# Shifted biases transposed at slots 3 and 4 of a unit, the reciprocal of the denominator behind them

### What is the reference?

```python
x = x + attention(layernorm(x))        # 4 images of 32 x 32 tokens, 384 channels, 12 heads of 32
x = x + experts(layernorm(x))          # one shared and three routed experts, top 2
...
q, k, v = heads(x @ Wq + bq), heads(x @ Wk + bk), heads(x @ Wv + bv)
attn = einsum('bqd,bkd->bqk', q, k) / sqrt(HD)
rel_bias_h = einsum('bhwc,hkc->bhwk', rq, Rh)      # relative position, rows
rel_bias_w = einsum('bhwc,wkc->bhwk', rq, Rw)      # and columns
attn = softmax(attn + rel_bias_h[..., :, None] + rel_bias_w[..., None, :])
out = einsum('bqk,bkd->bqd', attn, v) @ Wp + bp
```

### Which lines change?

`bt` moves from slots 0 and 1 to slots 3 and 4. The reciprocal of the denominator leaves the step `den` (VectorE, slot 2) and becomes the first part of `evac`, which moves from slot 2 to slot 5. `onsplit` moves from slot 7 to slot 9, and the key and value products each one slot later.

```diff
-KEYS_AT, V_AT, QUERIES_AT, PROJ_AT = (3, 10), (7, 10), 17, 13
+KEYS_AT, V_AT, QUERIES_AT, PROJ_AT = (4, 11), (8, 11), 17, 13
...
-BT_AT = 0
+BT_AT = 3
...
         if u:
-            at[LAG] += [("take", u - 1), ("den", u - 1), ("evac", u - 1)]
-            at[LAG + 5] += [("onsplit", u - 1)]
+            at[LAG] += [("take", u - 1), ("den", u - 1)]
+            at[BT_AT + 2] += [("evac", u - 1)]
+            at[BT_AT + 6] += [("onsplit", u - 1)]
...
-                    elif s[0] == "den":
-                        evacuated(ve, r, s)
-                        nc.vector.reciprocal(den, den).then_inc(inverted, 1)
                     elif s[0] == "evac":
                         u = s[1]
+                        evacuated(ve, r, ("den", u))
+                        nc.vector.reciprocal(den, den).then_inc(inverted, 1)
                         ve.wait_ge(inverted, r * BUNITS + u + 1)
                         ve.wait_ge(o_taken, r * BUNITS + u + 2)
                         nc.vector.tensor_tensor(on[:, :], on[:, :], den, ALU.mult).then_inc(normalised, 1)
```

### What did one profiled run look like?

One profiled execution on the slowest core, in us unless ns is written; L12 is line 12 of the kernel. 1 busy time (PEld: TensorE's weight loads), 2 busy tenths in 40 slices (PEclk: granted clock), 3 DMA queues, 4 the chain that ended last, 5 costly groups with the idle time before them and its releaser, 6 DMA issues. The chain is left out here.

```text
span 2852.5 us, 37836 instructions
## 1 busy us (share of the span) xinstructions
PE 2532.8 (89%) x12303; PEld 1870.3 (66%) x12303; DVE 1417.5 (50%) x2137; ACT 1041.8 (37%) x1763; POOL 1062.3 (37%) x701
## 2 busy tenths in 40 slices
PE   1699899899988998998957999999998999999997
PEld 1455555555545555555535888778886888878886
DVE  4466666567645765666643433443324433334334
ACT  1144454544444454545523222222222222232222
POOL 1066556656654655665542222222111222211222
PEclk9699999999989999999977999999999999999999
DMA  5333323332243333333332111041002111021110
GB/s 161 71 87 87 85 61 89 94 84 69 67 113 66 70 87 77 103 86 75 72 102 103 50 50 50 1 144 47 28 27 96 50 51 50 1 100 45 50 50 23
DMA packets 227800, 201.23 MB, mean 71 GB/s; under 512 B 118904, under 2 KB 194952, under 8 KB 225928
## 3 DMA queue, kind: packets, MB, share of 16 engines
q1 hardware_dynamic: 227592, 198.64, 26.0%
HBM read 119.68 MB, written 38.60 MB: 55 GB/s over the span
## 5 line engine op out<-in xcount | busy, mean ns | idle before, releaser
L521 POOL TENSOR_TENSOR psum_acc<-psum_acc,PT 128x512 f32<-128x512 f32 x480 | 610.8, 1286 | 184.3 <-ACT PT L597 179.1
L673 DVE TENSOR_REDUCE nm<-bank 128x1 f32<-128x512 f32 x800 | 539.2, 688 | 168.3 <-PE bank L790 165.1
L984 POOL TENSOR_TENSOR ws_lo<-raw,ws_hi 128x2304 fp32r<-128x2304 f32 x51 | 268.6, 5295 | 930.6 <-ACT ws_hi L1008 930.6
L597 ACT ACTIVATE PT<-bank 128x512 f32<-128x512 f32 x768 | 444.2, 597 | 462.6 <-PE bank L806 455.6
L1185 PE MATMUL bank<-hT_hi,ws_hi 128*128 128x512 f32 x1152 | 451.7, 392 | 5.7 <-issue 4.3
L1185 PE MATMUL bank<-hT_hi,ws_lo 128*128 128x512 f32 x1152 | 452.8, 393 | 0.0
L1185 PE MATMUL bank<-hT_lo,ws_hi 128*128 128x512 f32 x1152 | 452.7, 393 | 0.0
L1142 DVE TENSOR_TENSOR hid<-bank,hid 128x512 f32<-128x512 f32 x192 | 132.3, 689 | 537.2 <-PE bank L1185 537.2
L790 PE MATMUL bank<-K,Q 128*128 128x512 f32 x800 | 338.0, 433 | 8.3 <-DVE nm L673 2.2
L805 PE MATMUL bank<-Q,K 128*128 128x512 f32 x768 | 328.5, 428 | 18.0 <-DMA Q<-nmT 15.1
L806 PE MATMUL bank<-Q,K 128*128 128x512 f32 x768 | 309.6, 403 | 0.0
(11 more groups left out here) (130 smaller groups left out, 3205.6 us busy)
## 6 DMA issues: line engine op xcount, KB each, us to landing
raw<-in_gate SPq DMA_DIRECT2D x17, 1152.0 KB, 5.3
raw<-in_up SPq DMA_DIRECT2D x17, 1152.0 KB, 5.4
raw<-in_down SPq DMA_DIRECT2D x17, 1152.0 KB, 5.7
K<-staging SPq DMA_DIRECT2D x52, 256.0 KB, 4.3
g_dram<-spare SPq DMA_DIRECT2D x104, 128.0 KB
spare<-g_dram SPq DMA_DIRECT2D x52, 256.0 KB, 4.3
Q<-staging SPq DMA_DIRECT2D x100, 128.0 KB, 2.4
w_hi<-w_split SPq DMA_DIRECT2D x42, 192.0 KB, 3.2
```

Source lines behind the costliest of these rows:

```text
L521: nc.gpsimd.tensor_tensor(psum_acc[:, j, :], slot(s[1] - 1) if kt == 1 else psum_acc[:, j, :], slot(s[1]), ALU.add).then_inc(sum_done, 1)
L597: nc.scalar.activation(PT[:, n % PT_BUFS, :], st_ps[n % ST_BANKS][:, :], ACT.Exp).then_inc(exp_done, 1)
L673: nc.vector.tensor_reduce(nm[:, i % 2, i // 2:i // 2 + 1], mx_ps[i % 2][:, :], AX.X, ALU.max, negate=True).then_inc(mx_done, 1)
L984: nc.gpsimd.tensor_tensor(ws_lo[:, c, m, :], raw[:, m, :], ws_hi[:, c, m, :].bitcast(F32), ALU.subtract).then_inc(ws_ready, 1)
```

### What were the times without the change?

| | |
|---|---|
| median of 3 runs | 2853.36 us (2851.98 to 2855.78) |
| profiled execution | 2854.32 us, span 2852.5 us |
| busy, share of the span: TensorE, VectorE, ScalarE, GpSimd | 89%, 50%, 37%, 37% |
| mean granted TensorE clock | 0.946 |

### What did the forecast say?

TensorE was taken to set the pace at the head of 24 attention units: 130 us of bias wait removed, 90 us of new waits added, about 45 us gained, giving 2808 us, range 2760 to 2843 us.

### Did it help?

Run time went up by 0.99%.

The changed kernel took 2881.74 us in the median (2878.13 to 2887.52, 4 runs) against 2854.01 us before: ratio 1.0099, 95% interval 1.0081 to 1.0118. It is 28 us slower, where 45 us less were forecast.

What follows compares the result with a forecast made beforehand.

Steps and rivals of the forecast that it cites:

- The wait for the shifted biases costs 130 us and vanishes.: Head of each of 24 attention units: TensorE's wait loses about 5.5 us per unit, some 130 us, and should vanish.
- The slow matmuls behind the wait are part of its cost.: Head of each unit: after idling, the first score matmul took 0.78 us against 0.39 later; estimated 2 us more per unit.
- The reciprocal comes late for the maxima, 2 to 3 us per unit.: Slot 9: reciprocal and multiplication follow both bias subtractions on VectorE, delaying its first maximum; TensorE stalls 2 to 3 us.
- The key product waits 2.4 us for the first transpose's bank, in half of the units.: Slot 4, units with a key product: its first part needs the bank ScalarE and VectorE must clear, about 2.4 us.
- The two waits cost 90 us, so 45 remain.: All 24 units: both new waits cost some 3.7 us per unit, 90 us, against 130 removed; about 45 us remain gained.
- The strongest way to end slower: both stalls as long as the old wait, 2878 us.: Unit heads: TensorE also slow after each stall; two such heads in half the units cost some 25 us more than now.

### Why was the prediction wrong?

The main cause of the slower kernel is a part of the change that the prediction left out of its sum: the key and value products, moved one slot later. (An attention unit has 32 slots; even units carry the key products, odd ones the value products, each in two halves.) With the second products (and the first value product) put back to their old slots and all else as changed, the kernel took 2844.94 us in place of 2881.74: 37 us, more than the whole loss of 28. With the transposes at their old place, moving the products cost 28 us as well (2853.88 to 2882.30). The later reciprocal, multiplication and split by themselves cost nothing (2853.88 us, ratio 1.0006, interval 0.9990 to 1.0022).

- *The wait for the shifted biases costs 130 us and vanishes.* Right. TensorE's wait went from 90.0 us in 23 to a single one of 11.4 us ahead of the first unit. Slots 0 to 2 of all units shrank by 145.2 us; the two transposes that left them take 0.36 us each from start to start, 17 us in all, which leaves 128.
- *The slow matmuls behind the wait are part of its cost.* Right. In the kernel before the granted clock was 0.50 in the 5 us behind a wait of 3.97 us (the level of 1.2 GHz) and 1.00 in the next 5; in the changed kernel it was 1.00 through the same head. The Trainium skill, "TensorE: Matmul & The Clock Gate", Part 1, says that the clock is gated to half after idleness and released by activity. These stretches agree (0.50 and 1.00).
- *The reciprocal comes late for the maxima, 2 to 3 us per unit.* Right in mechanism, too large on the mean: at slot 9, TensorE waited 2.4 us in each odd unit and up to 1.75 us in half of the even ones, 37.9 us in 18 waits or 1.6 us per unit; slots 8 and 9 took 46.7 us more. With the reciprocal alone put ahead of the subtractions the kernel fell by 29 us. But the reason given was loose: the reciprocal stood behind both subtractions on VectorE before, too. What moved is its start, from when TensorE was at slot 3 or 4 to when it was at slot 5 or 6 (even units) or 8 (odd ones). Its length, 3.35 us against 0.69 us for a reduction of as many elements, makes it the piece to move; the Trainium skill, "VectorE: DVE Perf Modes", section "First, the fixed hardware budget", says that the reciprocal runs as a repeated division step, and the two durations agree with a long instruction.
- *The key product waits 2.4 us for the first transpose's bank, in half of the units.* Right: the wait was 2.5 us (32.0 us in 13), and with that product one slot later, alone, 29 us came back, as forecast. Slots 3 to 7 grew by 82.1 us all the same, 65 without the 17 us of transposes. Two things were not counted: TensorE ran slowly behind this wait, too (granted clock 0.58 in the 4 us behind one of 2.58 us), and in the four units with token transposes a third wait of up to 3.2 us followed.
- *The two waits cost 90 us, so 45 remain.* This is the step that failed, in two terms of the sum. The larger is one that it did not hold: the products' move was taken for free, with nothing past slot 9, and it costs 28 to 37 us by the two pairs of kernels above; the trace shows 44.2 us more there (38.4 in slots 10 to 16, 5.8 behind). The other is the size of the stalls. Without the second products' move, the transposes' move earned only 9 us in place of 45 (2853.88 to 2844.94, with the first key product a slot later among it): slots 3 to 9 then took 131 us more than before, 114 without the transposes, where 90 were forecast, for the reasons just named.
- *The strongest way to end slower: both stalls as long as the old wait, 2878 us.* That this is near the measured 2881.74 us is luck. The stalls were shorter than the old wait (2.4 and 2.5 us against 3.5), and the loss came from the products, which it does not name. Nor does its 25 us follow from its own figures: a second stall of 5.5 us in 12 units would be 66 us.

What the products' move costs is partly seen as waits, with a cause of its own in each kind of unit. In the odd units the trace names 10.4 us in 12 waits for the copied values' bank: the projection's first tile now comes ahead of the product's last piece, and the two banks that they share are dealt out by that order. The Trainium skill, "Perfetto Trace Analysis", section "Matmuls", asks that independent groups rotate through banks so that one's evacuation overlaps the next one's matmuls; the 0.85 us wait, which appears with the order alone, agrees.

In the even units 7.0 us in 16 waits are for the maxima's banks at slots 15 and 21. Of these, the 12 at slot 15 come, by the trace, from the copy of the second keys, whose second part VectorE did before while TensorE multiplied with the values (the eight matmuls of L817) and now does just ahead of the next maxima. With the second products back both kinds of wait are gone.

The rest has no line among the waits: with the transposes at their old place, moving the products made slots 13 and 15 of even units longer by 8.3 and 9.0 us in all, and slot 10, which lost a piece, gave back only 3.9. Some of the time added in slots 10 to 16 is merely shifted: slot 7 of odd units, which lost a piece of the first value product, became 8.3 us shorter in that pair. Neither order, of the banks or of the copies, was changed by itself.

The key product behind the transposes and the reciprocal ahead of them, together, brought the kernel to 2811.76 us, ratio 0.9864 (0.9842 to 0.9887) against the kernel before, with the products' second halves still late. So the idea of the change holds, and what it cost came from its order.

### What carries over to other kernels?

When work is moved to cover a wait, list everything that moves along with it and price each part at its new neighbours, by making one kernel for each part; here the part that looked like mere housekeeping cost more than the total. Where groups share two buffers in the order of a list, a move by one place changes who waits for whom, so write out the new order of banks before counting a slot as free. Look also at what the engine that copies a result away is asked for in that slot: here the same copy was hidden in one slot and held TensorE up in the next. And see when the engine behind a late step stands idle: the reciprocal's input was ready while VectorE idled, and it could go first.

### What was not expected of the hardware?

The mean granted clock rose, from 0.946 to 0.959, while the kernel became slower: the loss as a whole is one of waiting and order, not of a lower clock.

Pauses of the same length did not act alike. In the changed kernel TensorE waits 2.37 to 2.41 us for the maxima in each of the 12 odd units, and had been busy for 1.6 of the 4 us up to the end of the wait. In the next 4 us, with the engine busy throughout, the granted clock was 1.00 (the level of 2.4 GHz) in eight of these units and 0.60 to 0.66 in the other four, a mean of both levels. Behind the waits of 2.58 to 2.59 us for the biases' bank, in ten even units, it was 0.57 to 0.66 every time. What decides between the two outcomes is not shown by these runs.
